# A loop over batches written out as four copies with constant wait targets

### What is the reference?

```python
def xattn(Q, K):
    scores = jnp.einsum('btd,bsd->bts', K, K) * mask      # lower triangle
    return Q + jnp.einsum('bts,bsd->btd', scores, Q)
def ffn(x, weight):
    xq = quantize_activations(x @ H)                      # Hadamard 512, 4 bits
    return jnp.einsum('bsi,oi->bso', xq, ternary(weight))
x = x + xattn(layernorm(x), ctx_1024)
x = x + ffn(layernorm(x), L0_ffn_weight)
```

### What does the change do?

In each of the five engine streams the loop over the first three batches and the separate last batch become one Python loop, which writes the body out four times with a constant b.

```diff
-            with sp.Fori(0, B - 1) as b:
-                batch(b, False)
-            batch(B - 1, True)
+            for b in range(B):
+                batch(b, b == B - 1)
...
-            with pe.Fori(0, B - 1) as b:
-                batch(b, False)
-            batch(B - 1, True)
+            for b in range(B):
+                batch(b, b == B - 1)
...
-            with act.Fori(0, B - 1) as b:
-                batch(b, False)
-            batch(B - 1, True)
+            for b in range(B):
+                batch(b, b == B - 1)
...
-            with dve.Fori(0, B - 1) as b:
-                batch(b, False)
-            batch(B - 1, True)
+            for b in range(B):
+                batch(b, b == B - 1)
...
-            with pool.Fori(0, B - 1) as b:
-                batch(b, False)
-            batch(B - 1, True)
+            for b in range(B):
+                batch(b, b == B - 1)
```

### What did one profiled run look like?

The page is one execution under the profiler, slowest core; times in us unless marked ns, Lnnn a source line. Parts: engine busy times, 40 slices in busy tenths (PEclk is TensorE's granted clock), DMA queues, the critical chain, the costliest instruction groups (busy, mean ns, idle before and its releaser), DMA issues.

```text
span 329.7 us, 5379 instructions
## 1 busy us (share of the span) xinstructions
PE 296.0 (90%) x1656; PEld 238.3 (72%) x1672; DVE 279.3 (85%) x641; ACT 130.6 (40%) x260; POOL 209.5 (64%) x271
## 2 busy tenths in 40 slices
PE   3979999998999799988999799988999799999962
PEld 2767878676897678766797687866788687877740
DVE  3999699999977689999987689999997869888783
ACT  5636444444432344344442344344333333433220
POOL 0435567789456757778572956778754756778531
PEclk9999999999999999999999999999999999999996
DMA  7943201111101901221220731212220100000012
GB/s 247 362 178 113 81 35 64 66 66 65 64 34 69 285 28 45 69 75 48 63 81 32 223 127 32 64 64 64 64 78 29 52 2 1 32 34 32 32 34 95
DMA packets 14845, 26.58 MB, mean 81 GB/s; under 512 B 1648, under 2 KB 2032, under 8 KB 14832
## 3 DMA queue, kind: packets, MB, share of 16 engines
q1 hardware_dynamic: 14832, 26.42, 24.2%
HBM read 18.02 MB, written 8.39 MB: 80 GB/s over the span
## 4 chain that ended last, share of the span: by engine, by line
DVE 37%; PE 30%; issue 16%; ACT 7%; POOL 6%; DMA 1%; SPq 1%; DVEq 0%; POOLq 0%; ACTq 0%
PE ps_item L329 10%; PE ps_att L343 10%; DVE u L594 4%; DVE z_mean L588 4%; DVE z L582 3%; ACT v L470 3%; PE ps_ffn L376 3%; DVE h_max L606 3%; DVE q_int L621 3%; DVE y L633 2%; DVE q_full L575 2%; DVE a_lo L557 2%; DVE ut_lo L600 2%; PE ps_had L361 2%; PE ps_had L362 2%
## 5 line engine op out<-in xcount | busy, mean ns | idle before, releaser
L343 PE MATMUL ps_att<-q_hi,a_hi 128*128 128x512 f32 x144 | 61.8, 429 | 0.0
L817 POOL TENSOR_TENSOR y<-y,z 128x512 f32<-128x512 f32 x31 | 39.9, 1286 | 34.3 <-DVE y L633 34.3
L329 PE MATMUL ps_item<-kt_hi 128*128 128x512 f32 (+3 forms) x192 | 48.5, 374 | 11.9 <-DVE a_lo L557 6.9
L343 PE MATMUL ps_att<-q_lo,a_hi 128*128 128x512 f32 x144 | 58.6, 407 | 0.0
L343 PE MATMUL ps_att<-q_hi,a_lo 128*128 128x512 f32 x144 | 56.4, 392 | 0.0
L457 ACT CAST q_hi<-q_full 128x512 fp32r<-128x512 f32 x32 | 19.9, 621 | 87.6 <-DVE q_full L575 87.6
L329 PEld LDWEIGHTS ps_item<-kt_hi 128*128 128x128 f32 x192 | 32.8, 194 | 19.8 <-ACT kt_hi L445 6.3
L788 POOL TENSOR_TENSOR q_lo<-q_full,q_hi 128x512 fp32r<-128x512 f32 x32 | 42.6, 1332 | 5.0 <-ACT q_hi L457 5.0
L800 POOL TENSOR_TENSOR x_raw<-x_raw,q_full 128x512 f32<-128x512 f32 x32 | 43.6, 1362 | 0.0
L329 PE MATMUL ps_item<-kt_lo,kt_hi 128*128 128x512 f32 (+3 forms) x192 | 42.8, 345 | 0.0
L329 PE MATMUL ps_item<-kt_hi,kt_lo 128*128 128x512 f32 (+3 forms) x192 | 42.7, 345 | 0.0
(11 more groups left out here) (74 smaller groups left out, 597.5 us busy)
## 6 DMA issues: line engine op xcount, KB each, us to landing
kt_raw<-ctx_dram SPq DMA_DIRECT2D x32, 256.0 KB, 5.0
x_raw<-x_dram SPq DMA_DIRECT2D x32, 256.0 KB, 2.7
out_dram<-y SPq DMA_DIRECT2D x32, 256.0 KB, 2.0
w_raw<-weight_dram SPq DMA_DIRECT2D x4, 256.0 KB, 5.5
ident<-ident_dram SPq DMA_DIRECT2D x1, 64.0 KB, 3.2
had<-had_dram SPq DMA_DIRECT2D x1, 64.0 KB, 3.1
mask<-mask_dram SPq DMA_DIRECT2D x1, 64.0 KB, 3.6
```

Source lines behind the costliest of these rows:

```text
L329: last = nc.tensor.matmul(ps[:, 0:n], l[:, c, P * j:P * j + P], r[:, c, first:end], start=(n_step == 0), stop=(n_step == len(steps) - 1))
L343: last = nc.tensor.matmul(ps_att[i % 2][:], l[:, at:at + P], r[:, j, :], start=(n == 0), stop=(n == 3 * i + 2))
L817: nc.gpsimd.tensor_tensor(y[:, i % 4, :], y[:, i % 4, :], z[:, i % 4, :], ALU.add).then_inc(y_done, 1)
```

### What were the times without the change?

| | before |
|---|---|
| median of 3 runs | 332.51 us (332.21 to 333.1) |
| span of the profiled execution | 329.7 us |
| TensorE matmul busy | 296.0 us, 90% |
| VectorE busy | 279.3 us, 85% |
| GpSimd busy | 209.5 us, 64% |
| ScalarE busy | 130.6 us, 40% |
| chain that ended last, by engine | DVE 37%, PE 30%, issue 16% |
| instruction DMA, whole span | q8 7 packets, 0.11 MB; q14 6 packets, 0.05 MB |

### What was expected?

The prediction took VectorE, busy 85% of the span, to set the pace, with the matrix engine next. Its sum was 332.5 + 0.0 (saving) + 0.1 = 332.6 us, with a range of 331.2 to 334.8 us.

### Faster or slower?

Slower: a run takes 0.63% more time than it did.

| | before | written out |
|---|---|---|
| median of 10 runs | 333.11 us (332.21 to 333.62) | 335.70 us (332.29 to 336.44) |
| ratio, 95% interval | | 1.0063 [1.0041, 1.0086] |
| span of the profiled execution | 329.7 us | 330.5 us |
| time of that execution | | 332.29 us |
| mean granted clock in it | 0.990 | 0.984 |

The change makes the kernel slower by 0.63% by the recorded ratio (the two medians alone stand 0.78% apart). The ten times fall into two groups: four from 332.29 to 333.82 us and six from 335.67 to 336.44 us. The before kernel has no time above 333.62 us. "Long" means over 334.5 us here.

A forecast was written before the change was run, and what follows sets the result against it.

The forecast's parts named there:

- Register targets and the jump cost nothing on this path: Batches 0 to 2, all engines: register arithmetic and loop jumps run ahead while engines work; removing them saves 0.0 us.
- the difference between the two forms put at nothing: Over a batch end: 21.79 us with the loop, 21.85 us into constants, taken as equal within about 0.1 per batch.
- The other side: Batches 1 and 2: five engines' new code late behind load bursts, 1 us each, perhaps one at front; 335 us; slower 0.24.

### Why was the prediction wrong?

**The main cause.** Written out, TensorE's three waits ahead of a score block are packed so that the one that ends last, for VectorE's split, stands in a semaphore instruction ahead of the weight load, and TensorE starts 0.13 us after the split instead of 0.04 us. Its longest idle stretch, at the start of batches 1 to 3, grows from 1.70 to 1.80 us, and behind the longer one the granted clock falls from 2.4 to 1.2 GHz in some executions: in a traced one of 336.0 us it stood at 0.50 from 188.5 to 191.9 us, and that batch took 78.50 us instead of 76.92. Of all executions with TensorE's stream written out as in the change, 15 of 32 took 334.95 us or more (mean 335.9 us, the other 17 332.5 us). The mean granted clock of these 15 was 0.970 to 0.977, that of the 17 0.978 to 0.990. Of 87 executions with TensorE's loop kept and its idle stretch in the passes at 1.68 to 1.71 us, none took more than 333.93 us. With the loop kept and the stretch lengthened to 2.35 us by two small VectorE operations, four of four took 335.97 us or more; 1.9 us of that is the operations themselves, and the traced one had the clock at 0.50 right behind one of the stretches, which cost 1.57 us. With everything written out, and the repeated waits for the split keys taken out, the stretch was 1.70 us and the kernel ran at 1.0001 [0.9981, 1.0020] of the one before; with the stretch cut to 1.33 us by two matmuls whose result nobody reads, at 1.0006 [0.9991, 1.0021]. Neither had a long execution in ten.

How much the median moves depends on how many of ten executions are long: it was 335.70 us with six and 332.76 us with four, when the same kernel was measured again; the second lies inside the predicted range of 331.2 to 334.8 us.

**"Register targets and the jump cost nothing on this path."** Right: a written-out batch is no faster, 76.96 us against 76.87 us, so leaving out the register arithmetic and the jump saves nothing.

**The step that failed: the difference between the two forms put at nothing, and no term for the clock.** The prediction compared the stretch over a batch end, 21.79 us in a loop pass, with 21.85 us in the written-out last batch, took the two forms as equal and closed the sum at 332.5 + 0.0 + 0.1 = 332.6 us. The 0.06 us was the visible part of the cause: TensorE's idle stretch in that trace was 1.68 us in the loop and 1.78 us in the written-out batch, and this was not looked up. As time on the path it is nothing, some 0.1 us per batch. What was missing from the sum is a term for TensorE's clock, which the forecast did not consider at all. The long executions, about half, took 3.4 us more than the short ones. In the traced one 1.58 us of this is the fall behind the idle stretch. The trace before could not have given that price: no fall follows its one stretch of 1.78 us.

**The other side.** The prediction's way to a slower kernel, new code that arrives late and stalls the engines 1 us in each of two batches and at the front, named about 335 us. That this is near the measured median of 335.70 us is luck: the mechanism is another. The code grew from 7 and 6 fetched packets to 13 and 11, and the kernel with the same 13 and 11 fetches and shorter idle stretches had no long execution in ten. In the traced long one TensorE was busy for 3.40 of the 3.40 us in which its clock was low behind the idle stretch, and each batch of the short execution on the page kept its 76.96 us. The Trainium skill, "Runtime: NRT & Kernel Launch", section "Instruction fetch mechanics", says that the sequencer fetches the next block while it runs the present one and that the cost is mostly hidden. The runs agree: with nearly twice the fetches, and the idle stretch at 1.70 us, the ratio was 1.0001. The upper end of the range, 334.8 us, stands just under that price and holds nothing for a fall of the clock.

**What stays open.** The length of the idle stretch alone doesn't decide. The 336.0 us execution passed the stretches at 109 us (1.79 us) and 264 us (1.77 us) at full clock, and the traced execution with the lengthened stretches passed two of 2.36 and 2.44 us at full clock. The kernel before has one of 1.78 us ahead of its last batch and had no long execution in 67; the kernel with all streams but TensorE's written out has one of 1.80 us there and had none in ten. Why one falls and another doesn't, the runs don't settle. Only one long execution with 1.8 us stretches was traced; that the other 14 had such a fall is inferred from their times and mean clocks, and where they had it is not known. Of the 3.1 us between it and a short one, 1.05 us lie in the tail, where the clock was low for longer, and 0.48 us at the front; it is not shown whether they follow from the same cause. A lengthening of exactly 0.1 us with the loop kept was not tried. The two kernels with the written-out stream and the shorter stretch ran in a round with a chip of its own, in which the changed kernel itself was not run, though the four executions with stretches of 2.35 us were long there.

### What carries over to other kernels?

Writing out a loop whose register work is hidden gains nothing, and it changes how waits are packed into instructions: look up what happens at the wait that ends last. Where TensorE has one idle stretch of some 1.7 us per batch, as here, 0.1 us more of it can bring a fall of the clock that costs 1.6 us; taking out repeated waits, or putting matmuls whose result nobody reads into the stretch, left no long execution in ten of each. When the times of a kernel fall into two groups, the trace of a short execution doesn't show the cause; compare the mean granted clock of the executions and trace a long one.

### What did the runs show of the hardware?

- TensorE's clock was seen to fall behind an idle stretch of 1.79 us between matmuls: 0.50 of full clock from 188.5 to 191.9 us, after a stretch that ended at 187.7 us. Other stretches of 1.77 to 2.44 us were passed at full clock. A stretch of time lies at 1.00 or 0.50; the 0.63 of one row is a mean over both. The Trainium skill, "TensorE: Matmul & The Clock Gate", section "What's actually happening", gives the same two levels, 1.2 and 2.4 GHz, and says that activity releases the lower one. The rows agree: after 3.4 us at 0.50, with TensorE busy all through, the clock is back at 1.00.
- With the late wait on a semaphore instruction ahead of the weight load TensorE started 0.13 us after its releaser, with the wait on the weight load itself 0.04 us after it.
- Two VectorE operations of 128x2 took 0.75 us together ahead of the splits at a batch end, where 0.2 us had been expected; in the first batch they took 0.23 us.
